# VectorE's order of work within a pair of expert tiles, and the moment at which late expert weights are asked for

## What was changed

VectorE's order for a pair p was: products, copies of results of pair p - 1, table load, copies of tails and `dn2` tile by tile, copy of `hT`. It becomes: products, table load, copies of results, copy of `hT`, both copies of `dn2`, four copies of tails. The tails get a semaphore of their own, which TensorE waits for ahead of the tail products. SyncE asks for the late weights once six tiles have been turned, not one.

```diff
-            sp.wait_ge(M["m0"]["t_done"], 1)
+            sp.wait_ge(M["m0"]["t_done"], 6)
             experts(L0, n0 - LATE, n0 - last, w_gu0, w_dn0, w_late)
...
-                def dn_second(p):
+                def experts_of(p):
                     if 2 * p >= L.tiles:
+                        return None
+                    return nc.values_load_multi_w_load_instructions(
+                        d["etab"][0:1, 4 * p:4 * p + 4], engines=(mybir.EngineType.DVE,), min_val=0, max_val=top)[1]
+
+                def dn_second(p, offs):
+                    if offs is None:
                         return
-                    _, offs = nc.values_load_multi_w_load_instructions(
-                        d["etab"][0:1, 4 * p:4 * p + 4], engines=(mybir.EngineType.DVE,), min_val=0, max_val=top)
-                    for t in range(2):
-                        s = 2 * p + t
-                        if s >= 2:
-                            dve.wait_ge(m["d_done"], s - 1)
-                        if L is L0 and s == late_tile:
-                            dve.wait_ge(w_late, 2 * LOAD)
+                    if p >= 1:
+                        dve.wait_ge(m["d_done"], 2 * p)
+                    if L is L0 and 2 * p <= late_tile < 2 * p + 2:
+                        dve.wait_ge(w_late, 2 * LOAD)
+                    even, even_second, odd, odd_second = offs
+                    V.tensor_copy(dn2[:, 0, :], arena[:, bass.ds(even_second + L.gu, H)]).then_inc(m["dn_second"], 1)
+                    V.tensor_copy(dn2[:, 1, :], arena[:, bass.ds(odd_second + L.gu, H)]).then_inc(m["dn_second"], 1)
+                    for t, b, off in ((0, 0, even), (0, 1, even_second), (1, 0, odd), (1, 1, odd_second)):
                         r = slice(t * BLOCK, t * BLOCK + L.tail)
-                        for b in range(2):
-                            V.tensor_copy(tails[r, b, :], arena[r, bass.ds(offs[2 * t + b] + L.gu + H, H)])
-                        V.tensor_copy(dn2[:, t, :], arena[:, bass.ds(offs[2 * t + 1] + L.gu, H)]).then_inc(m["dn_second"], 1)
+                        V.tensor_copy(tails[r, b, :], arena[r, bass.ds(off + L.gu + H, H)]).then_inc(m["tails_in"], 1)
...
                         product(s)
+                    offs = experts_of(p)
                     if p >= 1:
                         y_copy(2 * p - 2)
                         y_copy(2 * p - 1)
-                    dn_second(p)
                     ht_copy(p)
+                    dn_second(p, offs)
...
+                    if 2 * p < L.tiles:
+                        pe.wait_ge(m["tails_in"], 4 * (p + 1))
                     for s, off in zip(tiles_of(p), offs):
                         t = s % 2
                         y, r = bank[6 + t], slice(t * BLOCK, t * BLOCK + L.tail)
```

More of the change, by code:

```diff
@@ L271, in mk_xattn_ffn @@
             m = {n: sem(f"{L.name}_{n}") for n in (
-                "xn_ready xn_stored rt_T rt_Tsb logits exp_in exp_out onehots t_done xT_copied gu_second dn_second g_done "
+                "xn_ready xn_stored rt_T rt_Tsb logits exp_in exp_out onehots t_done xT_copied gu_second dn_second tails_in g_done "
                 "sg_ready h_ready ht_done hT_copied d_done y_copied ").split()}
```

## The computation

```python
x = x + _L0_xattn_ref(_layernorm(x), ctx_2048)
x = x + _L0_ffn_ref(_layernorm(x), router_w, router_b, gate_w, up_w, down_w, shared...)
x = x + _L1_xattn_ref(_layernorm(x), ctx_2048, ctx_2048, gamma)
x = x + _L1_ffn_ref(_layernorm(x), gate_w, w1, w2, w3, sw1, sw2, sw3)
...
logits = xf @ router_w.T + router_b
top_vals, top_idx = jax.lax.top_k(logits, K)
...
g = jax.nn.silu(jnp.einsum('th,eih->tei', xf, gate_w))
u = jnp.einsum('th,eih->tei', xf, up_w)
routed = jnp.einsum('tei,ehi,te->th', g * u, down_w, combine)
```

## Baseline

| What | Value |
|---|---|
| Time, median of 3 runs | 429.84 us (426.48 to 432.18) |
| Profiled execution: time, span | 427.56 us, 425.8 us |
| TensorE busy | 343.6 us (81%) |
| VectorE busy | 271.4 us (64%) |
| ScalarE busy | 194.0 us (46%) |
| GpSimd busy | 185.0 us (43%) |
| Gather of a tile's rows, L515, x68 | 977 ns each on GpSimd |
| Scatter of a tile's results, L504, x68 | 1049 ns each on GpSimd |
| Copy of results, L990, x68 | 420 ns each on VectorE |
| Copy of tails, L956, x136 | 296 ns each on VectorE |

### Its profile

One profiled execution on the slowest core, in us unless ns is written; L12 is line 12 of the kernel. 1 busy time (PEld: TensorE's weight loads), 2 busy tenths in 40 slices (PEclk: granted clock), 3 DMA queues, 4 the chain that ended last, 5 costly groups with the idle time before them and its releaser, 6 DMA issues.

```text
span 425.8 us, 8440 instructions
## 1 busy us (share of the span) xinstructions
PE 343.6 (81%) x2392; PEld 194.7 (46%) x2392; DVE 271.4 (64%) x842; ACT 194.0 (46%) x452; POOL 185.0 (43%) x321
## 2 busy tenths in 40 slices
PE   0019699768989899898999869999876698885997
PEld 0019564424444444444444558666553344442455
DVE  2997869313666655666555487999777266565174
ACT  1368453243545444454443036999812454540010
POOL 2000001382767766676653217666600657744100
PEclk9999855997999999999999988999976999999899
DMA  7999999085332322333354387920020223321341
GB/s 236 365 223 363 226 351 255 22 261 161 99 100 77 100 87 90 97 85 94 108 164 155 115 340 254 228 67 2 2 97 3 86 75 100 91 74 47 124 151 49
DMA packets 35038, 59.88 MB, mean 141 GB/s; under 512 B 4178, under 2 KB 23346, under 8 KB 34994
## 3 DMA queue, kind: packets, MB, share of 16 engines
q1 hardware_dynamic: 26850, 40.41, 32.4%
q0 software_dynamic: 6528, 17.83, 13.6%
q10 hardware_dynamic: 1616, 1.11, 0.9%
HBM read 47.28 MB, written 12.06 MB: 139 GB/s over the span
## 4 chain that ended last, share of the span: by engine, by line
PE 39%; DVE 26%; issue 14%; DVEq 9%; DMA 5%; POOL 4%; ACT 3%; SPq 0%; ACTq 0%; POOLq 0%
PE bank L1414 8%; DVEq L946 8%; PE bank L1246 6%; PE bank L1426 5%; DVE xn L956 4%; DVE hT L977 4%; DVE dn L957 3%; PE bank L1477 3%; PE bank L1465 3%; PE bank L1159 2%; PE bank L1385 2%; DMA xg<-m_xn,tab 2%; DVE ysb L990 2%; PE bank L1259 2%; DMA x_sb<-x 2%
## 5 line engine op out<-in xcount | busy, mean ns | idle before, releaser
L1385 PE MATMUL bank<-arena,xT 128*64 x272 | 94.7, 492 | 2.4 <-ACT xT L647 2.4
L515 POOL DMA_INDIRECT xg<-m_xn,tab x68 | 66.5, 977 | 65.9 <-PE bank L1367 30.4
L1387 PE MATMUL bank<-xn,xT 128*64 128x384 f32 (+1 forms) x272 | 94.7, 492 | 0.0
L504 POOL DMA_INDIRECT m_ys<-ysb,dest x68 | 71.3, 1049 | 44.3 <-DVE ysb L990 26.6
L636 ACT ACTIVATE xn<-arena 128x768 f32 (+1 forms) x68 | 56.3, 827 | 20.8 <-issue 20.5
L956 DVE COPY xn<-arena 64x256 f32 (+1 forms) x136 | 35.0, 296 | 37.2 <-issue 36.1
L1385 PEld LDWEIGHTS bank<-arena,xT 128*64 128x64 f32 x272 | 35.0, 139 | 44.5 <-issue 43.6
L1414 PE MATMUL bank<-arena,hT 128*64 x136 | 36.4, 390 | 20.2 <-DVE hT L977 20.2
L990 DVE COPY ysb<-bank 128x256 f32<-128x256 f32 x68 | 25.7, 420 | 40.2 <-PE bank L1428 40.2
L647 ACT ACTIVATE xT<-bank 128x512 f32<-128x512 f32 (+1 forms) x36 | 21.3, 591 | 56.1 <-PE bank L1367 56.1
L654 ACT ACTIVATE sg<-bank 128x192 f32<-128x192 f32 (+1 forms) x71 | 22.7, 320 | 39.8 <-PE bank L1387 34.1
(11 more groups left out here) (196 smaller groups left out, 670.2 us busy)
## 6 DMA issues: line engine op xcount, KB each, us to landing
arena<-w_gu SPq DMA_DIRECT2D x3, 3456.0 KB, 21.9
arena<-m_ys SPq DMA_DIRECT2D x8, 512.0 KB, 5.8
arena<-w_dn SPq DMA_DIRECT2D x6, 576.0 KB, 13.8
arena<-w_gu SPq DMA_DIRECT2D x2, 1408.0 KB
arena<-w_dn SPq DMA_DIRECT2D x3, 864.0 KB, 22.3
m_xn<-xn SPq DMA_DIRECT2D x2, 1024.0 KB, 9.6
arena<-m_ys SPq DMA_DIRECT2D x8, 256.0 KB, 3.8
arena<-w_dn SPq DMA_DIRECT2D x7, 192.0 KB, 9.1
```

What stands on the lines that cost most here:

```text
L504: nc.gpsimd.indirect_dma_start(out=ys_d[L.name], out_offset=bass.IndirectOffsetOnAxis(ap=dest[:, s:s + 1], axis=0), in_=ysb[:, s % BUFS, : ...
L515: nc.gpsimd.indirect_dma_start(out=xg[:, b, :], out_offset=None, in_=xn_d[L.name], in_offset=bass.IndirectOffsetOnAxis(ap=d["tab"][:, s:s ...
L1385: T.matmul(out[0:BLOCK, 0:2 * J2], xT[:, s % 4, c, 0:BLOCK], arena[:, bass.ds(off + c * 2 * J2, 2 * J2)], start=(c == 0), stop=(c == C - 1 ...
L1387: ins = T.matmul(out[BLOCK:P, 0:2 * J2], xT[:, s % 4, c, BLOCK:P], gu2[:, s % 2, cols], start=(c == 0), stop=(c == C - 1), tile_position=( ...
```

## Forecast, written ahead of the run

TensorE was taken as nearly full in the tile stages, waiting in every pair for VectorE's late copy. Savings of 18 us over 33 pairs plus 4 us at the start, 22 us, gave 408 us, range 402 to 416.

## Measured

Run time went down by 7.0%.

The changed kernel takes 398.82 us (median of 4 runs, 398.21 to 400.51) against 428.89 us of the kernel before in the same runs: a ratio of 0.930, with an interval of 0.923 to 0.937, or 30 us less. Medians and ranges here are of all executions of a kernel; those more than 1.5% above its fastest count as slow, and the ratios and their 95% intervals leave them out. The forecast was 408 us with a range of 402 to 416: the direction was right and the gain a third larger than forecast. The profiled execution took 398.21 us, its span is 396.4 us.

What follows compares the result with a forecast made beforehand.

Steps and rivals of the forecast that it cites:

- the start, up to the third pair: At the start, freeing a gather from the late weights' load and running gate products at full clock: 4 us saved.
- the price of a pair: Tile stages, both layers: TensorE's wait for VectorE's copy removed, counted at 0.55 us for each of 33 pairs, 18 us.
- the loss of 0.72 us: Layer 0, between last gate product and down product: time lost per pair, so 5.69 us could fall to 4.97 us.
- about 5 us: VectorE's own round per pair (products, table load, five groups of copies), estimated from the timeline at about 5 us.
- time in which VectorE waits for TensorE anyway: Each pair: the 1.15 us table load moves into VectorE's waiting time, helping remove TensorE's wait for the turned intermediate.
- The late request: At the start: late weights asked for after six turned tiles, gather some 3 us and clock about 1 us better.
- No longer delay that gather: At the start: the late weights would stop delaying the gather that takes 6.61 us, some 3 us saved.
- whose others land in about 2.9 us: At the start: the other gathers land in about 2.9 us, against 6.61 us for the one delayed.
- The strongest way to the other side: Pairs fall only 0.1 us and late weights delay later gathers equally: 426 us; chance of within 2% 0.07.

## Review

### Why the prediction was right in direction and too small

The main cause of the 30 us: TensorE no longer waits for VectorE in every pair of tiles (the round in which all engines handle two tiles). The forecast named this cause. A pair of layer 0 fell from 5.82 us in the mean to 5.09 us and a pair of layer 1 from 5.62 to 4.84 us, and from 120 to 200 us TensorE is busy for 80.00 of 80 us, where it was 72.76.

By terms, from the two profiled executions (spans 425.8 and 396.4 us, 29.4 us apart):

| Term | Forecast | Measured |
|---|---|---|
| the pairs: 22 of layer 0 and 9 of layer 1 | 31 of the 33 counted at 0.55: 17 | 16.15 + 6.99 = 23.1 |
| the start, up to the third pair | 4 | 5.0 |
| between the layers (nothing changed there) | 0 | -2.2 |
| the end of layer 1 | 0 | 3.4 |

- The step that failed is the price of a pair, "I therefore count 0.55 us for each of 33 pairs"; it is 0.73 us in layer 0 and 0.78 us in layer 1. Two things made it too small. First, the loss of 0.72 us was read in a pair of 5.88 us and taken off a pair of 5.69 us, although pairs of 5.65 to 6.19 us took turns; the mean was 5.82 us. All of them fell to 5.1 us, so the mean was the right base. Second, the remainder was cut from 0.72 to 0.55 us because VectorE's and GpSimd's rounds of "about 5 us" were expected to bind. In layer 0 the base is the larger part: 0.55 us off 5.69 us gives a pair of 5.14 us, and 5.09 us was measured. In layer 1 the bound was too high: there 0.55 us off the mean gives 5.07 us, and 4.84 us was measured.

- The rounds did not bind at 5.09 us. With one reduction a pair that nobody needs added to VectorE (0.32 us), pairs of layer 0 stayed at 5.09 us; with three (1.16 us) they rose to 5.32 us. With part of TensorE's work left out, pairs first fell to 4.72 us, with TensorE waiting for VectorE's products: that is about VectorE's round. GpSimd was read rightly as nearly full: its two gathers and two scatters with their issue take 5.13 us by the starts in the timeline (139.27, 144.41, 149.54 us), a little more than TensorE's pair of 5.10 us, and 5.14 us in layer 1 (339.37, 344.51 us), where the pairs took 4.88 us. But GpSimd works ahead of TensorE (before the change 20 of its waits in layer 0 were for TensorE to free a buffer), and its lead hides that. With less work on TensorE it took about twelve pairs before TensorE waited for gathers, in the one execution that was profiled; and in three other kernels one pair near the end of layer 0 took 5.37 to 5.47 us, with VectorE waiting 1.0 to 1.3 us for a scatter. That this is the end of GpSimd's lead fits the numbers, and no run tested it alone.

- The table load was put into "time in which VectorE waits for TensorE anyway", and the copy of the turned intermediate ahead of the weights' copies; both were said to remove the wait. Right, and more than needed: with the load moved alone pairs of layer 0 took 5.17 us (405.87 us in all), with the order changed alone 5.11 us (407.22 us), both with the late weights still asked for early. Each cures nearly the whole wait, since either leaves the copy in time for the last gate product.

- The late request was priced at 4 us: a gather of 6.61 us freed, and the products behind it at full clock. The measured 5.0 us hold 1.2 us from ahead of the first pair, where the profiles with any edit lie between 92.0 and 96.6 us; the second and third pairs together brought 3.9 us. By itself the late request brought 4.6 us between medians (424.26 against 428.89 us) and 2.7 us by the ratio (0.994, interval 0.988 to 0.999); undoing it in the changed kernel gave 401.06 us, 1 to 2 us more and not clear of the noise. What was not foreseen is that the load then slows the next gather without slack: the third pair grew from 5.58 to 6.68 us. "No longer delay that gather" was right and "whose others land in about 2.9 us" too hopeful: the eighth tile's gather took 5.94 us. The Trainium skill, "DMA: Bandwidth & Descriptors", section "Queues, rings and completion order", says that each DMA engine serves the queues that have work in turn, packet by packet; by that rule a gather and a weight load in flight share the engines. The traces fit it, though they do not show the order of packets: gathers of 5.94 and 6.61 us stand beside a median of 2.9 us, and with one expert asked for at a time the third pair was 5.10 us, where it was 7.11 us in the changed kernel in the same runs.

- The end of layer 1 was left out of the sum. There the last down products have nothing ahead of them to hide VectorE's work, so the whole of it is waited for: 3.50 us before and 1.67 us after. And the granted clock fell behind the longer wait. Timeline, stretch and the next products in the chain of waits, in the kernel before:

```profile
393.73 0.42 PE L1414 MATMUL bank<-arena,hT 128*64 x1 [3.50 <-DVE hT L977]
...
394.00:398.00 4.00, 4.00 (x19) 1.67 (x16) 1.26 (x5) 0.00 (x0) 1.37 (x2) 0.63 0.06 18
...
395.61 11.94 PE bank L1246 x24
```

and in the kernel after:

```profile
365.87 0.43 PE L1417 MATMUL bank<-arena,hT 128*64 x1 [1.67 <-DVE dn L955]
...
366.00:370.00 4.00, 3.97 (x22) 1.79 (x23) 2.25 (x10) 0.00 (x0) 2.34 (x3) 1.00 0.22 79
...
367.65 10.50 PE bank L1249 x24
```

The third number from the end of a stretch is the granted clock: 0.63 before, a mean of its two levels of 1.2 and 2.4 GHz, and 1.00 after. The wait is 1.8 us shorter and the next 24 products take 1.4 us less: nearly all of the 3.4 us.

- The strongest way to the other side, that VectorE's and GpSimd's rounds bind at once and a pair falls by 0.1 us, did not come. Its second half did in part: the late weights delay a later gather, and the third pair grew by 1.1 us.

The stretch between the layers took 2.2 us more after. It differs among the profiles by up to 5 us with the same code (101.3 to 106.1 us), so nothing is made of it.

### What to carry to other kernels

An engine at 64% busy can cost the fullest engine a wait in every round; look at what its queue does between the event that it waits for and the output that another engine waits for, and move everything else (register loads, copies for later) out of that stretch. The Trainium skill, "Perfetto Trace Analysis", section "Optimizing Scalar/DVE Operations", says that where ScalarE or VectorE is not saturated but causes bubbles on other engines, breaking up instructions may let work finish sooner. Here no instruction was broken up, and their order alone, or the place of one table load, brought 5% (ratios of 0.950 and 0.949). Price such a wait as the mean round now less the bottleneck's own work in a round, not as the idle time of one row, and count the last round, where nothing hides the wait, by itself. A bulk load that slows a transfer without slack was not cured here by asking two tiles later, since it met a scatter instead. Asked for one expert at a time it lengthened no pair among the third to tenth, though the time, 396.14 against 399.97 us, is not clear of the noise.

### What the runs showed that was not expected

The idle time ahead of VectorE's copies of results is put down to TensorE (1.16 us in each pair), although the table load ends it: with the load put behind the copies it was 0.58 us, so about half of the 1.16 us is a wait for TensorE and the rest goes with the load. With three more reductions on VectorE it was 0.35 or 0.85 us, and with less work on TensorE up to 1.2 us were labelled "issue". So a label of "waiting for TensorE" ahead of an instruction that follows register loads may hide the loads, and their bare cost is not constant.

Pairs before the change took 5.65 to 6.19 us in a repeating pattern, and every one of those in layer 0 took 5.09 to 5.11 us after, but for the last pair and the one that meets the late weights' transfer. The longer pairs went with a longer "issue" on VectorE (the load took 0.96 us in one pair and 1.31 us in the next); with VectorE off the path no such pattern is left.
